# Values of layer 0 projected once and spread over partitions by DMA, and a last norm with its squares on ScalarE

## The diff under test

In both attentions of layer 0 the values are projected once (111 rows, two matmuls in the place of six). ScalarE copies the product into a tile v3 of three row widths, each holding the heads of its own place in a group of three and zeros elsewhere. SyncE's queue writes v3 to DRAM with one transfer for each image, waits for them, and reads the whole back into vB with the rows on the 3 x 37 partitions; these calls stand between the transfers of the relative scores. The three copies of the input on ScalarE and the masked multiplications on VectorE go. In the last norm, ScalarE squares and sums each group's rows; the statistics on VectorE and the multiplications by the norm's weight on GpSimd go, and VectorE takes two instructions a group for scale, weight and residual. The spans of the last step become 5, 4 and 2 groups, those of the first gathers 7 and 4, and the gathers of the last two groups stand behind the first span's scales.

```diff
+V_MOVES = 16 * (PER + 1)
...
-SPANS = ((0, 4), (4, 8), (8, 11))
+SPANS = ((0, 7), (7, 11))
+ENDS = ((0, 5), (5, 9), (9, 11))
...
+        for L, t in ((a1, y_rows), (a2, x_T)):
+            L["v3"] = t[0:TOK].rearrange("p a b -> p (a b)")
+            L["v_dram"] = nc.dram_tensor("values_" + L["tag"], [PER, PAD, E], F32, kind="Internal").ap()
...
+        rel_loads += [(L["v_dram"][:, TOK:PAD, :].rearrange("j p e -> j (p e)"), A["c_spare"][0:PER, :]) for L in (a1, a2)]
...
+            def values_through(L, n):
+
+                kept, before_, written = n + 1, V_MOVES * n, V_MOVES * n + 16 * PER
+                after(sp, L["s_v_moved"], before_, V_MOVES * GROUPS)
+                sp.sem_inc(s_idle, 1)
+                sp.wait_ge(L["s_v3"], kept)
+                for j in range(PER):
+                    sp.dma_start(L["v_dram"][j, 0:TOK, :].rearrange("(r k) e -> k r e", r=HPC),
+                                 L["v3"][j * SEQ:(j + 1) * SEQ, :].rearrange("p (r e) -> p r e", r=HPC))\
+                        .then_inc(L["s_v_moved"], 16)
+                sp.wait_ge(L["s_v_moved"], written)
+                after(sp, L["s_c_psum"], n)
+                sp.dma_start(L["vB"][:], L["v_dram"].rearrange("j p e -> p j e")).then_inc(L["s_v_moved"], 16)
+
+            def first_layer(n, last=False, r0=True, f3=True):
+                if r0 and not last:
+                    next_patches(n)
+                if f3:
+                    values_through(a2, n - 3)
+                if r0:
+                    relative_block(n)
+                    values_through(a1, n)
...
+            def project_once(L, n, p):
+
+                for c in range(CT):
+                    last = nc.tensor.matmul(L["v_psum"], L["xT"][:, c, :], mat(f"{p}_Wv", c), start=(c == 0), stop=(c == CT - 1))
+                last.then_inc(L["s_v_psum"], 1)
...
-                after(pe, a1["s_vB"], n)
+                after(pe, a1["s_v3"], n)
...
-                            after(pe, a2["s_vB"], n - 2)
+                            after(pe, a2["s_xT"], n - 2)
                         if u == 2:
+                            after(pe, a2["s_v3"], n - 2)
                             pe.wait_ge(a1["s_qT"], n + 1)
...
-                    project_values(a2, n - 3, "f")
+                    project_once(a2, n - 3, "f")
                     scores(a2, n - 3)
...
-                    after(pe, a2["s_vB"], n - 2)
+                    after(pe, a1["s_v_moved"], V_MOVES * n, V_MOVES * GROUPS)
                     contexts(a1, n - 1)
...
-                    project_values(a1, n, "a")
+                    project_once(a1, n, "a")
...
-                    after(pe, a2["s_vB"], n - 2)
+                    after(pe, a2["s_v_moved"], V_MOVES * (n - 2), V_MOVES * GROUPS)
                     contexts(a2, n - 3)
...
-                for c in range(CT):
-                    last = nc.scalar.activation(
-                        L["x3"][:, c].rearrange("p j (r k) -> p j r k", r=HPC),
-                        src[:, c * TOK:(c + 1) * TOK].rearrange("p (j k) -> p j k", k=SEQ)[:, :, None, :]
-                        .to_broadcast([128, PER, HPC, SEQ]), ACT.Identity,
-                        bias=col(p + "_b1", c), scale=col(p + "_g1", c))
-                last.then_inc(L["s_x3"], 1)
+
+            def values_kept(L, n):
+
+                act.wait_ge(L["s_v_psum"], n + 1)
+                after(act, L["s_v_moved"], V_MOVES * n - 16, V_MOVES * GROUPS)
+                whole = HEADS // HPC * HPC * HD
+                own = bass.AP(tensor=L["v3"].tensor, offset=L["v3"].offset,
+                              ap=[L["v3"].ap[0], [E + HD, HPC], [HPC * HD, HEADS // HPC], [1, HD]])
+                nc.scalar.activation(
+                    own,
+                    L["v_psum"][:, 0:whole].rearrange("p (t r d) -> p r t d", r=HPC, d=HD), ACT.Copy)
+                nc.scalar.activation(L["v3"][:, whole:E], L["v_psum"][:, whole:E], ACT.Copy).then_inc(L["s_v3"], 1)
...
                     spread_queries(a1, n)
-                    after(act, a1["s_c_psum"], n)
-                    copy_three(a1, n)
                     distances(n, (3,))
                 if r1:
                     ctx_out(a1, n - 1)
                 if f4:
                     normed_T(n - 4, router0_psum[0])
+                if r0:
+                    values_kept(a1, n)
                 if r1:
                     ctx_T(a1, n - 1, "a_bv")
                 if f3:
...
+            spent = [t[:, i * E:(i + 1) * E] for t in (
+                *(L["kB"][0:TOK].rearrange("p c k h -> p (c k h)") for L in (a1, a3)),
+                x_T[0:TOK].rearrange("p c t -> p (c t)"), x_rows[0:TOK].rearrange("p t e -> p (t e)")) for i in range(PARTS)]
+            for i, (lo, hi) in enumerate(ENDS):
+                for g in range(lo, hi):
+                    act.wait_ge(s_fin_added, g + 1)
+                    nc.scalar.activation(spent[g], SRC[:, g * E:(g + 1) * E], ACT.Square, scale=E ** -0.5,
+                                         accum_out=fin["ms"][:, g:g + 1]).then_inc(s_fin_square, 1)
...
                 if f3:
-                    values(a2, n - 3)
                     shift(a2, n - 3, causal_mask)
...
-                if r0:
-                    values(a1, n)
                 if f4:
...
-            def last_added(k, i):
-
-                lo, hi = SPANS[i]
-                dve.wait_ge(s_both[k][i], 16 * (hi - lo))
+            def last_added(k, lo, hi, done):
+
+                dve.wait_ge(done, 16 * (hi - lo))
                 for g in range(lo, hi):
                     x = SRC[:, g * E:(g + 1) * E]
                     at = g * EXPERTS + k
                     last = nc.vector.scalar_tensor_tensor(x, y_both[k][g][0:TOK, :], gates[:, at:at + 1], x, ALU.mult, ALU.add)
-                mlink(last)
-
-            def last_statistics(i):
-
-                lo, hi = SPANS[i]
+                    if k:
+                        last.then_inc(s_fin_added, 1)
+                if not k:
+                    mlink(last)
+
+            def last_rows(i, lo, hi):
+
+                dve.wait_ge(s_fin_rstd, i + 1)
                 for g in range(lo, hi):
-                    last = nc.vector.bn_stats(fin["st"][:, g, :], SRC[:, g * E:(g + 1) * E])
+                    x = SRC[:, g * E:(g + 1) * E]
+                    last = nc.vector.scalar_tensor_tensor(x, x, fin["rs"][:, g:g + 1], row("g_n2"), ALU.mult, ALU.mult)
                 mlink(last)
                 for g in range(lo, hi):
-                    last = nc.vector.bn_aggr(fin["mv"][:, g, :], fin["st"][:, g, :])
-                mlink(last)
-                mean, va = fin["mv"][:, lo:hi, 0], fin["va"][:, lo:hi]
-                mlink(nc.vector.tensor_tensor(va, mean, mean, ALU.mult))
-                nc.vector.tensor_tensor(va, va, fin["mv"][:, lo:hi, 1], ALU.add).then_inc(s_fin_stat, 1)
-
-            def last_rows(i):
-
-                lo, hi = SPANS[i]
-                dve.wait_ge(s_fin_rstd, 2 * i + 2)
-                for g in range(lo, hi):
                     h = H[:, g * E:(g + 1) * E]
-                    dve.wait_ge(s_fin_rows, g + 1)
-                    nc.vector.scalar_tensor_tensor(h, SRC[:, g * E:(g + 1) * E], fin["rs"][:, g:g + 1], h,
-                                                   ALU.mult, ALU.add).then_inc(s_fin, 1)
-
-            for i in range(len(SPANS)):
-                last_added(0, i)
-            for i in range(len(SPANS)):
-                last_added(1, i)
-                last_statistics(i)
+                    nc.vector.tensor_tensor(h, h, SRC[:, g * E:(g + 1) * E], ALU.add).then_inc(s_fin, 1)
+
+            for i, (lo, hi) in enumerate(SPANS):
+                last_added(0, lo, hi, s_both[0][i])
+            for i, (lo, hi) in enumerate(ENDS):
+                last_added(1, lo, hi, s_both[1][i])
                 if i:
-                    last_rows(i - 1)
-            last_rows(len(SPANS) - 1)
-
+                    last_rows(i - 1, *ENDS[i - 1])
+            last_rows(len(ENDS) - 1, *ENDS[-1])
...
-            def last_scales(k):
-                lo, hi = SPANS[k]
-                pool.wait_ge(s_fin_stat, k + 1)
-                va, rs = fin["va"][:, lo:hi], fin["rs"][:, lo:hi]
-                nc.gpsimd.tensor_scalar(va, va, EPS_R, None, ALU.add).then_inc(s_fin_rstd, 1)
-                pool.wait_ge(s_fin_rstd, 2 * k + 1)
-                nc.gpsimd.tensor_tensor(rs, va, half[:, 0:1].to_broadcast([TOK, hi - lo]), ALU.pow)\
-                    .then_inc(s_fin_rstd, 1)
-                for g in range(lo, hi):
-                    x = SRC[:, g * E:(g + 1) * E]
-                    nc.gpsimd.tensor_tensor(x, x, row("g_n2"), ALU.mult).then_inc(s_fin_rows, 1)
-
-            for i in range(len(SPANS)):
-                get_both(1, i)
-                if i:
-                    last_scales(i - 1)
-            last_scales(len(SPANS) - 1)
+            def last_scales(i):
+
+                lo, hi = ENDS[i]
+                pool.wait_ge(s_fin_square, hi)
```

(112 more changed lines are left out.)

## The program it belongs to

```python
# layer 0, both attentions (x: the attention's own input)
v = heads(x @ Wv + bv)
ctx = jnp.einsum('bhqk,bhkd->bhqd', probs, v)
# layer 1, after the second mixture: the end of the kernel
def _rmsnorm(x, w):
    var = jnp.mean(x * x, axis=-1, keepdims=True)
    return w * (x * jax.lax.rsqrt(var + EPS_NORM))
src = src + _moe(src, gate_w, w1, w2)
return _rmsnorm(src, norm2_w)
h = h + _L1_ffn_ref(_layernorm(h), ...)
```

## The kernel as it stood

| what | value |
|---|---|
| median time (lowest to highest) | 1066.73 us (1063.72 to 1068.28) |
| profiled execution: time, span | 1067.69 us, 1066.0 us |
| PE busy over the span | 898.1 us, 84% |
| DVE, ACT, POOL busy | 488.5, 357.8, 239.9 us |
| 150 to 300 us (turns of layer 0): PE, DVE, ACT busy | 147.74, 114.90, 79.22 us |
| granted TensorE clock in 150 to 300 us | 1.00 of full speed |

### Profiler output for the unedited kernel

One profiled execution on the slowest core, in us unless ns is written; L12 is line 12 of the kernel. 1 busy time (PEld: TensorE's weight loads), 2 busy tenths in 40 slices (PEclk: granted clock), 3 DMA queues, 4 the chain that ended last, 5 costly groups with the idle time before them and its releaser, 6 DMA issues.

```text
span 1066.0 us, 17822 instructions
## 1 busy us (share of the span) xinstructions
PE 898.1 (84%) x6072; PEld 704.7 (66%) x6073; DVE 488.5 (46%) x1205; ACT 357.8 (34%) x841; POOL 239.9 (23%) x374
## 2 busy tenths in 40 slices
PE   5577999999998777979979796999999988799920
PEld 3455788887786553868868654778888775377710
DVE  3333677777776453010111113677677654211135
ACT  0223555555554220222222421464554541021100
POOL 0121222222221134000000012232332113500075
PEclk9789999999997677899989997999999986899965
DMA  5844444434430222042142540000000001234431
GB/s 208 253 143 122 109 123 121 121 96 121 121 84 2 84 79 63 30 140 89 39 166 71 182 144 26 10 18 9 13 13 6 1 2 34 75 123 154 153 89 52
DMA packets 74673, 92.95 MB, mean 87 GB/s; under 512 B 53160, under 2 KB 58712, under 8 KB 71844
## 3 DMA queue, kind: packets, MB, share of 16 engines
q1 hardware_dynamic: 68948, 65.87, 21.0%
q0 software_dynamic: 5376, 12.87, 3.9%
q10 hardware_dynamic: 304, 13.63, 3.5%
HBM read 68.76 MB, written 38.39 MB: 101 GB/s over the span
## 4 chain that ended last, share of the span: by engine, by line
PE 62%; DVE 12%; issue 9%; DMA 6%; ACT 5%; POOL 3%; SPq 2%; DVEq 1%; POOLq 0%; ACTq 0%
PE banks L565 7%; PE banks L828 6%; PE banks L816 6%; PE banks L576 5%; PE banks L587 4%; PE banks L868 4%; PE banks L609 4%; PE banks L876 3%; PE banks L629 3%; PE banks L914 3%; PE banks L638 2%; PE banks L598 2%; PE banks L939 2%; PE banks L620 2%; PE banks L549 1%
## 5 line engine op out<-in xcount | busy, mean ns | idle before, releaser
L828 PE MATMUL banks<-sb_x_T,sb_w_up 128*128 128x256 f32 (+1 forms) x448 | 100.4, 359 | 15.0 <-issue 15.0
L1237 ACT ACTIVATE sb_mid<-banks,sb_b_up 128x256 f32<-128x256 f32 x112 | 52.8, 474 | 142.0 <-PE banks L828 142.0
L828 PEld LDWEIGHTS banks<-sb_x_T,sb_w_up 128*128 128x128 f32 x448 | 80.9, 200 | 28.9 <-issue 18.7
L816 PE MATMUL banks<-sb_w_dn,sb_mid 128*128 128x256 f32 x368 | 97.0, 384 | 0.0
L1811 DVE TENSOR_SCALAR sb_x_T<-banks,sb_cols 128x256 f32<-128x256 f32 x30 | 14.9, 538 | 159.8 <-issue 150.1
L816 PEld LDWEIGHTS banks<-sb_w_dn,sb_mid 128*128 128x128 f32 x368 | 67.3, 192 | 7.4
L549 PE MATMUL banks<-sb_mats 128*128 128x512 f32 (+1 forms) x142 | 68.9, 631 | 0.0
L576 PE MATMUL banks<-sb_mats,sb_causal_pT 128*111 128x256 f32 x264 | 64.6, 396 | 0.0
L576 PEld LDWEIGHTS banks<-sb_mats,sb_causal_pT 128*111 128x111 f32 x264 | 47.4, 184 | 12.2 <-issue 1.7
L2097 POOL DMA_DIRECT2D XS_dram<-sb_y_rows x14 | 10.1, 719 | 200.4 <-DVE sb_y_rows L1825 200.4
L2073 POOL DMA_INDIRECT XS_dram<-sb_SRC,sb_slot x44 | 42.2, 960 | 40.9 <-issue 40.9
(11 more groups left out here) (299 smaller groups left out, 1810.5 us busy)
## 6 DMA issues: line engine op xcount, KB each, us to landing
sb_w_up<-in_e_w SPq DMA_DIRECT2D x8, 1024.0 KB, 5.3
sb_w_dn<-in_e_w SPq DMA_DIRECT2D x8, 1024.0 KB, 7.6
scratch_k<-sb_mid SPq DMA_DIRECT2D x11, 511.0 KB, 3.3
scratch_q<-sb_mid SPq DMA_DIRECT2D x11, 511.0 KB, 3.5
sb_w_up<-in_g_w SPq DMA_DIRECT2D x8, 512.0 KB, 4.4
sb_w_dn<-in_g_w SPq DMA_DIRECT2D x8, 512.0 KB, 5.2
sb_x_rows<-XS_dram SPq DMA_DIRECT2D x15, 256.0 KB, 2.8
sb_x_rows<-in_xT SPq DMA_DIRECT2D x11, 333.0 KB, 2.9
```

Of the source, the lines that this page charges most:

```text
L816: return nc.tensor.matmul(bank[5 + t][:, 0:E], mid[:, f, t * TILE:(t + 1) * TILE], w_dn[b][:, f * E:(f + 1) * E], start=(f == 0), stop=(f ...
L828: last = nc.tensor.matmul(bank[f % RING][:, 0:n * TILE], w_up[b][:, at:at + 128], x_T[:, c, 0:n * TILE], start=(c == 0), stop=(c == CT - 1))
L1237: nc.scalar.activation(mids[0][:, f, :], bank[f % RING][:, 0:STEP], ACT.Gelu, bias=b_up[b][:, f:f + 1])\
```

## Expected

Layer 0's turns were taken as bound by TensorE, with the 26.0 us relative-score loop close behind. Savings of 17 (full turns) + 7 (partial turns) + 4 (end) = 28 us gave 1039 us; predicted 1040, range 1023 to 1056.

## On the chip

The edit cost 20.9% of the run time.

The changed kernel takes 1289.97 us (1287.44 to 1291.54) against 1067.51 us for the kernel before: a ratio of 1.209, 95% interval 1.205 to 1.213, or 222 us more. The forecast was 1040 us. Times are medians of all executions, and ratios leave out executions over 1.5% above the fastest of the same kernel.

The account below looks back on a forecast made before the run.

Parts of the forecast that it names:

- should cost little as long as SyncE's queue keeps up: Layer 0 turns: relative values have about a turn to land, causal ones most of a turn; no cost given in the sum.
- The prediction's strongest way to slower: SyncE's in-order queue: two blocking round trips delay relative transfers 3 us; turns about 28.5 us, kernel about 1072; slower 0.07.
- the 1 us that it took off the loop: Relative-score loop in layer 0: VectorE's sums queue behind the embedding, which TensorE reaches about 1.9 us sooner; about 1 us saved.
- seven turns: The full turns of layer 0: each 2.4 us shorter, 17 us together; seven partial turns add about 7 us.
- 4 us gained at the end: Last added rows to last output rows, 8.6 us: a two-group last span without statistics and GpSimd's weight saves about 4.
- TensorE's saving of 3.6 us a turn: Layer 0's two value products, 2.59 and 2.84 us a turn, each lose two thirds: 1.73 and 1.89 us.
- The loop of the relative scores: Layer 0: scores to DRAM, back, added, normalised, to the next transpose; 26.0 us long, so TensorE hides only 1.4 us.
- the forecast 25.0: Layer 0: a turn, from one transpose of relative probabilities to the next, falls from 27.40 to about 25.0 us.

## Looking back

### Why the prediction was wrong

The forecast was 1040 us, faster; measured were 1289.97 us, 222 us slower than before.

**The main cause: each write of the values to DRAM went by 37 partitions, and such a write ran through about one of the 16 DMA engines.** Three writes, 333 rows of 1 KB in all, took 16.9 us to the read-back, and over a stretch of 13 us within it the share of the 16 engines that was busy was 0.07 (one engine is 0.0625); two such round trips took 33.4 us of a turn of 50.9 us. With each write cut into 32 and 5 partitions, and nothing else altered, the round trip of the causal values took 3.5 us and the kernel 1088.43 us: 201.5 of the 222.5 us were gone. The Trainium skill, "DMA: Bandwidth & Descriptors", in the section on why a DMA increments its semaphore by 16 and not by 1, says that a transfer runs on the largest number of engines up to 16 that divides the slowest dimension of both sides, so that 37 gives one engine and 32 gives sixteen. The trace agrees: the share of 0.07 is about one engine of 16, and writes of 32 and 5 partitions brought 16.9 us to 3.5 us.

**The step that failed** is the sentence that the new transfers have about a turn to land and "should cost little as long as SyncE's queue keeps up". It gave the transfers no term in the sum, from neither their shape nor a row; with them a turn took 50.9 us, and with them left out 30.1 to 30.8. The kernel before moves its other rows of 37 partitions in parts of 32 and 5; the diff showed that the new ones were not cut.

**The other side was named, but mis-sized.** The prediction's strongest way to slower was that two blocking round trips in SyncE's in-order queue delay the relative scores by 3 us, for turns of 28.5 us and a time of 1072 us. (These do not quite add up: 26.0 + 3 is 29.0, or 28.0 with the 1 us that it took off the loop, and seven turns at 28.5 with 4 us gained at the end give 1070 us.) The place was right: the relative scores left 0.44 us after the read-back ahead of them. The size was not: a turn grew by 23.5 us, from 27.4 to 50.9. The order in the queue was not what cost it: with the relative scores put ahead of the waits, and the 37-partition writes kept, the kernel still took 1265.86 us and 47.5 us a turn. The writes still took 6.8 us to issue, and the issue of the relative scores right behind them took 4.55 us in the place of 0.3 to 0.4.

**TensorE's saving of 3.6 us a turn, of which 2.4 were to come out, is real in the instructions and did not reach the time.** A value product fell to 1.03 us at the full clock, against 2.59 and 2.84: 3.4 us together. The loop of the relative scores (out to DRAM, back, added, normalised) was rightly seen as the limit behind TensorE, but the time in which its rows land was taken as fixed, and it is not. With all value transfers left out the turn was 30.1 to 30.8 us, not the forecast 25.0 and longer than the 27.4 of before. Once a turn ScalarE's queue issues a fill of zeros in DRAM (1.28 MB), behind the causal contexts of TensorE. TensorE now reached these 6.0 us after the relative scores had left, not 8.3, and the fill was issued 1.38 us before the last rows of the relative scores had been issued; in the kernel before it was 0.42 us behind. Those rows then landed 7.0 us after their issue, not 1.4. With the writes cut, moving that fill alone took the kernel from 1088.43 to 1058.32 us, which shows the collision; cutting it into pieces of 8 KB gave 1078.02 us. With no value transfers the fill was not moved, but in the one turn of that run that has none, the last, the sums of the relative scores came 25.1 us after those of the turn before, against 27.6 us in the same turn of the kernel before. So the forecast turn of 25.0 us is borne out by that one turn alone; that the fill accounts for the whole of the longer ones is read from the rows and was not tried.

**The end of the kernel gave more than forecast.** 4 us were expected, from the stretch between the start of the last added rows and the last output rows, which fell by 3.1 us (8.6 to 5.5). With the new norm alone the kernel took 1059.39 us, 10 us less (7 to 13). From the first gather of the second rows to the end, the traces show 30.1 against 38.9 us, 8.8 us less. Of these, 3.6 us lie ahead of the last added rows: the forecast left out that GpSimd's scales and products by the norm's weight had stood between the gathers (one gap of 5.4 us, now 1.8). The other 2.1 us lie behind the last output rows, where the last store has two groups in the place of three.

**What is left of the values.** With the cut writes and the moved fill the kernel is at 1058.32 us, about where the new norm alone brings it (1059.39 us). By the two ratios (0.986, 0.982 to 0.990, and 0.991, 0.988 to 0.994) projecting the values once was worth about 5 us in the best form tried, which is not clear of noise.

### What to carry to other kernels

Before adding a transfer, look at its partition count: 37 partitions in one transfer used about one DMA engine of 16 here, and 32 + 5 took a fifth of the time. Before counting on time taken off the busiest engine, walk the other loops of a turn and ask which transfers the faster engine will issue earlier, and what they will then run into: here the turn became 3 us longer when 3.6 us of TensorE's work were taken out of it, and a fill that had been issued just behind the relative scores' rows came to be issued ahead of them. Keep a transfer that must be short away from a bulk fill, even one issued from another queue.

### What the runs showed of the hardware

Issuing took longer behind a backlog: three writes of 37 partitions took 6 to 7 us to issue, six writes of 32 and 5 partitions 2.13 us where nothing stood in the way, and one write of the relative scores 4.55 us right behind the three writes of 37, against 0.3 to 0.4 elsewhere. That an issue waits for the engine that it goes to fits these numbers; no run tried it by itself.

A bulk transfer from ScalarE's queue held up small ones from SyncE's by 6 us: from the last issue to the sum it was 7.4 us, and 1.4 us with the fill issued later. The Trainium skill, "DMA: Bandwidth & Descriptors", section "Issuing engines are not separate DMA queues", says that transfers run on the same 16 DMA engines whichever engine issued them; the trace agrees.

Where TensorE waited, its granted clock fell: 0.69 of full speed over 150 to 540 us after the change, against 1.00 over 150 to 300 us before. The same four matmuls took 1.91 us at one time in the turn (granted clock 0.55 over 243 to 246 us, so mostly the lower level of 1.2 GHz, after TensorE had waited 4.59 us for the relative values) and 1.03 us at another (1.00 over 273 to 276 us, the level of 2.4 GHz), and the page's busy TensorE time rose from 898.1 to 941.4 us with fewer matmuls in it.
